# Second-layer expert up products in plain fp32 instead of three split products, with longer rings

**Profile.** One profiled execution on the slowest core, in us unless ns is written; L12 is line 12 of the kernel. 1 busy time (PEld: TensorE's weight loads), 2 busy tenths in 40 slices (PEclk: granted clock), 3 DMA queues, 4 the chain that ended last, 5 costly groups with the idle time before them and its releaser, 6 DMA issues. The chain is left out here.

```text
span 1238.7 us, 21772 instructions
## 1 busy us (share of the span) xinstructions
PE 1004.7 (81%) x6457; PEld 874.1 (71%) x6457; DVE 813.1 (66%) x2614; ACT 697.0 (56%) x1313; POOL 638.7 (52%) x811
## 2 busy tenths in 40 slices
PE   3278678799999986789999979889999999987740
PEld 3277668588888875467778768778888888876630
DVE  6999887156755845457884686886655764764428
ACT  5245644947665555588886538593464634642214
POOL 0376537777744676453736272315714775545540
PEclk9588989799999988889999989999999999989985
DMA  9273256245433427744422236346423355986547
GB/s 305 84 143 117 68 177 186 80 148 155 138 92 112 135 90 230 234 112 143 155 73 80 81 117 215 109 142 203 147 94 107 116 176 182 312 302 207 186 157 231
DMA packets 114459, 190.15 MB, mean 154 GB/s; under 512 B 18008, under 2 KB 75368, under 8 KB 113640
## 3 DMA queue, kind: packets, MB, share of 16 engines
q1 hardware_dynamic: 96168, 151.17, 40.3%
q0 software_dynamic: 18176, 37.60, 8.8%
HBM read 130.92 MB, written 68.40 MB: 161 GB/s over the span
## 5 line engine op out<-in xcount | busy, mean ns | idle before, releaser
L1262 POOL DMA_INDIRECT ys<-yo,yidx x312 | 309.5, 992 | 335.7 <-DVE yo L2249 164.0
L1038 POOL DMA_INDIRECT xs<-zp,sli x256 | 259.3, 1013 | 182.4 <-DVE sli L1853 107.8
L1289 PEld LDWEIGHTS bank<-ew,hid 128*128 128x128 f32 x1248 | 158.8, 201 | 25.1 <-ACT hid L1689 11.0
L1289 PE MATMUL bank<-ew,hid 128*128 128x129 f32 (+1 forms) x1248 | 164.6, 285 | 14.5 <-ACT hid L1689 7.9
L1289 PE MATMUL bank<-lf,hid 128*128 128x128 f32 x1024 | 124.7, 282 | 14.6 <-DVE hid L2353 12.9
L1289 PEld LDWEIGHTS bank<-lf,hid 128*128 128x128 f32 x1024 | 122.0, 198 | 19.7 <-DVE hid L2353 9.7
L1698 ACT ACTIVATE hid<-bank,ew 128x256 f32<-128x256 f32 (+1 forms) x108 | 59.7, 568 | 114.7 <-PE bank L1281 91.8
L1279 PE MATMUL bank<-xhi,ew 128*128 128x256 f32 (+1 forms) x216 | 77.4, 358 | 23.2 <-DMA ew<-wall 13.8
L1476 PE MATMUL bank<-xt,ew 128*128 128x256 f32 (+1 forms) x216 | 80.4, 505 | 18.9 <-ACT hid L1689 7.1
L2244 DVE TENSOR_TENSOR yo<-bank,ew 128x258 f32<-128x258 f32 x78 | 31.2, 422 | 88.2 <-PE bank L1289 46.7
L2249 DVE TENSOR_TENSOR yo<-bank,ew 128x256 f32<-128x256 f32 (+1 forms) x54 | 29.2, 541 | 74.2 <-PE bank L1289 60.8
(11 more groups left out here) (369 smaller groups left out, 2413.7 us busy)
## 6 DMA issues: line engine op xcount, KB each, us to landing
ew<-wall SPq DMA_DIRECT2D x54, 706.0 KB
ew<-wall SPq DMA_DIRECT2D x54, 322.5 KB
xg<-xs SPq DMA_DIRECT2D x48, 260.0 KB
yy<-ys SPq DMA_DIRECT2D x8, 1032.0 KB
yy<-ys SPq DMA_DIRECT2D x8, 1024.0 KB, 5.9
xg<-xs SPq DMA_DIRECT2D x60, 130.0 KB
ys<-yo,yidx POOLq DMA_INDIRECT x312
xs<-sel_in SPq DMA_DIRECT2D x32, 130.0 KB, 3.1
```

Of the source, the lines that this page charges most:

```text
L1038: g.indirect_dma_start(xs[SET_OF[layer][b]], bass.IndirectOffsetOnAxis(ap=sli[:, c, t:t + 1], axis=0), zp[:, n % ZR, k, :], None).then_inc ...
L1262: g.indirect_dma_start(ys[q], bass.IndirectOffsetOnAxis(ap=yidx[:, u % 4, j:j + 1], axis=0), yo[:, u % 2, j, 0:w], None).then_inc(ysd[u % ...
L1289: ins = mm(bank[:, o * n:(o + 1) * n], hid[:, h, j * P:(j + 1) * P], w(k), start=(k == 0), stop=(k == len(slots) - 1))
```

**Timings so far.**

| what | value |
| --- | --- |
| time before, median of 3 | 1231.24 us (1230.9 to 1235.54) |
| the profiled execution's own time | 1240.56 us |
| its span in the profile | 1238.7 us |
| TensorE (PE) busy | 1004.7 us, 81% of the span |
| VectorE (DVE) busy | 813.1 us, 66% |
| ScalarE (ACT) busy | 697.0 us, 56% |
| GpSimd (POOL) busy | 638.7 us, 52% |
| DMA moved | 190.15 MB, mean 154 GB/s |
| mean granted TensorE clock | 0.927 of full speed |
| layer 1's expert tiles, first and last up product | 773 to 1193 us |
| splitting of weights, first and last | 77 to 348 us |

**Task.**

```python
p1 = einsum('btd,ndh->nbth', x, rw1) + rb1      # 8 experts, d = 128, h = 256
p2 = einsum('btd,ndh->nbth', x, rw2) + rb2      # the up products
glu = silu(p1) * p2
routed_all = einsum('nbth,nhd->nbtd', glu, rw3) + rb3
routed = sum(weights[..., None] * take(routed_all, top-2 indices))
```

**Patch.** The layer-1 up product becomes one plain fp32 matmul on weights loaded unsplit from the input and on rows kept in `xt`, the buffer that layer 0 uses too. The split into `xhi` and `xlo` goes, with one VectorE subtraction for each tile, and so do the 8 chunks that split expert weights (`NW_CHUNKS` falls from 13 to 5). The up weights of an expert take 512 instead of 1024 columns. The rings grow: weights 3 to 5, results 2 to 3, index sets 4 to 8. The durations of the scheduler and all its offsets are new, so the order of stages on every engine can differ; nothing else in the stages changes.

```diff
-ER = 3
+ER = 5
+YR = 8
+YO = 3
...
-NW_CHUNKS = E + NS + 3
+NW_CHUNKS = NS + 3
...
-        "X1": "PE .6 ACT .6 DVE .83", "E1u": "PE 2.98 ACT 1.28 DVE 1.4", ...
+        "X1": "PE .6 ACT .6 DVE .22", "E1u": "PE 3.6 ACT 1.28 DVE 1.4", ...
...
-PULL = {"start": -2703.1, "rows": 1399.92, ...
+PULL = {"start": -539.5, "rows": 5243.6, ...
...
+                if e == "PE" and p in ("start", "norm", "route", "prep", "att", "mlp"):
+                    us *= 1.08
...
-W1UP, W1REST = 1024, 256 + 128 + 4
+W1UP, W1REST = 512, 256 + 128 + 4
...
-        xhi, xlo = sb("xhi", [P, 2, C], F32R), sb("xlo", [P, 2, C], F32R)
+        xt = sb("xt", [P, 2, C])
-        yo = sb("yo", [P, 2, 4, YW])
-        yidx = sb("yidx", [P, 4, 4], I32)
+        yo = sb("yo", [P, YO, 4, YW])
+        yidx = sb("yidx", [P, YR, 4], I32)
...
-                if k <= E:
-                    sp.dma_start(wall[1][k - 1, :, 0:C], hi).then_inc(raw_out, 16)
-                    sp.dma_start(wall[1][k - 1, :, C:2 * C], lo).then_inc(raw_out, 16)
...
+                    for q, name in enumerate(("r1", "r2")):
+                        sp.dma_start(wall[1].rearrange("e p w -> p e w")[:, :, 2 * P * q:2 * P * q + 2 * P],
+                                     wpack[:, PACK[name]:PACK[name] + HC * E, :].rearrange("p (e k) n -> p e (k n)", k=HC)).then_inc(w3_out, 16)
...
-                    up = ew[:, u % ER, 0:W1UP].bitcast(F32R)
+                    up = ew[:, u % ER, 0:W1UP]
                     for k in range(2):
                         for m in range(2):
-                            q = 2 * m + k
-                            fill(s, i, three(take(s, i, 2 * k + m)[:, 0:n], blk(up, q), blk(up, 4 + q), xhi[:, u % 2, 0:n],
-                                             xlo[:, u % 2, 0:n]), 2 * k + m)
+                            fill(s, i, mm(take(s, i, 2 * k + m)[:, 0:n], blk(up, 2 * m + k), xt[:, u % 2, 0:n], start=True, stop=True),
+                                 2 * k + m)
...
-                        a_(xhi[:, u % 2, 0:n], bank[:, 0:n], ACT.Copy).then_inc(empty, 1)
+                        a_(xt[:, u % 2, 0:n], bank[:, 0:n], ACT.Copy).then_inc(empty, 1)
...
-                        v.tensor_tensor(xlo[:, u % 2, 0:n], bank[:, 0:n], xhi[:, u % 2, 0:n].bitcast(F32), ALU.subtract).then_inc(empty, 1)
                     dve.wait_ge(xg_in[u % XR], 16 * (u // XR + 1))
-                    if u >= 4:
-                        dve.wait_ge(ysd[u % 2], sent_before(u - 2, u % 2))
+                    if u >= YR:
+                        k = (u - YR) % YO
+                        dve.wait_ge(ysd[k], sent_before(u - YR + 1, k))
...
-                    if u >= 2:
-                        dve.wait_ge(ysd[u % 2], sent_before(u, u % 2))
+                    if u >= YO:
+                        dve.wait_ge(ysd[u % YO], sent_before(u, u % YO))
```

More of the change, by code:

```diff
@@ L77, in sent_before @@
 def sent_before(u, k):
-    return sum(16 * rows_of(*TILES[v]) // P for v in range(k, u, 2))
+    return sum(16 * rows_of(*TILES[v]) // P for v in range(k, u, YO))
 def tile_stage(kind, u):
@@ L125 @@
         "SU": "PE 1.56 ACT .69 DVE .75", "SD": "PE 3.74 DVE .69", "SS": "SP 1.4", "U1": "PE .86 ACT .6", "D1": "PE 3.74 DVE .69",
[1 row of a table removed]
[1 row of a table added]
 HALF = {"LX": "SP .5", "X0": "PE .38 ACT .56 DVE .22", "E0u": "PE 1.03 ACT .84", "E0d": "PE 1.06 DVE .43 POOL 2.3",
-        "X1": "PE .38 ACT .38 DVE .55", "E1u": "PE 1.62 ACT .84 DVE .87", "E1d": "PE 1.06 DVE .42 POOL 2.3"}
+        "X1": "PE .38 ACT .38 DVE .22", "E1u": "PE 1.92 ACT .84 DVE .87", "E1d": "PE 1.06 DVE .42 POOL 2.3"}
 HALF = {s: tuple(zip(w.split()[::2], map(float, w.split()[1::2]))) for s, w in HALF.items()}
@@ L146 @@
 ENGINES = ("PE", "DVE", "ACT", "POOL", "SP")
[L148 to L153, removed]
+PULL = {"start": -539.5, "rows": 5243.6, "late": 4402.02, "rest": -2636.49, "norm": -531.36, "route": 3279.94,
+        "prep": 3441.65, "split": -2943.58, "att": 1043.5, "mlp": 1996.85, "lambda": -3538.03, "gamma": 112.52,
+        "again": -668.11, "dot": -3268.08, "spill": 6430.93, "tails": 3839.85, "tables": 462.03, "weights": -7509.68,
+        "lx": 2199.96, "lw": -7669.48, "x": -291.34, "up": 5503.74, "down": 2112.57, "load1": -4530.15,
+        "yl": -2495.19, "comb": -2593.13, "turn": -1071.93, "rank": 2835.26, "lru": -240.3, "mlp1": 975.26,
+        "shared": 2824.33, "yf": -1973.47, "fin": -2873.77, "out": -2104.4}
 OVERLAP = {"PE": 0.2, "DVE": 0.09, "ACT": 0.11, "POOL": 0.0}
@@ L307, in needs @@
         out += [(("W3", (1,)), "SP"), (("WR", (0,)), "SP")] if u == 0 else []
-        out += [(("WS", (NW_CHUNKS - 1,)), "SP")] if u == BASE[NSETS] else []
     elif s in ("X0", "X1"):
         out = {"PE": [(("LX", i), "SP")], "ACT": [(tile_stage("Eu", u - 2), "PE")] if u >= 2 else [],
-               "DVE": [(tile_stage("Ed", u - 4), "POOL")] if u >= 4 else []}[e]
-        out = out + ([(("WS", (NW_CHUNKS - 1,)), "SP")] if on == ("X1", "DVE") else [])
+               "DVE": [(tile_stage("Ed", u - YR), "POOL")] if u >= YR else []}[e]
+        pass
     elif s in ("E0u", "E1u") and e == "PE":
-        out = [(("LW", i), "SP"), (tile_stage("X", u), "ACT" if s == "E0u" else "DVE")]
+        out = [(("LW", i), "SP"), (tile_stage("X", u), "ACT")]
     elif s in ("E0u", "E1u") and e == "ACT":
@@ L318, in needs @@
         out = {"PE": [(tile_stage("Eu", u), "ACT" if s == "E0d" else "DVE")],
-               "DVE": [(tile_stage("Ed", u - 2), "POOL")] if u >= 2 else [], "POOL": [(tile_stage("X", u), "DVE")]}[e]
+               "DVE": [(tile_stage("Ed", u - YO), "POOL")] if u >= YO else [], "POOL": [(tile_stage("X", u), "DVE")]}[e]
     elif on == ("WL", "SP"):
@@ L665, in fused_kernel @@
         xg = sb("xg", [P, XR, 4, XW])
-        before1 = ctx.enter_context(ExitStack())
-        xt, staged = sb("xt", [P, 2, C], scope=before1), sb("staged", [P, 2, C], scope=before1)
-        before1.close()
-        xhi, xlo = sb("xhi", [P, 2, C], F32R), sb("xlo", [P, 2, C], F32R)
+        xt = sb("xt", [P, 2, C])
         hid = sb("hid", [P, HD + HE, C])
-        yo = sb("yo", [P, 2, 4, YW])
-        yidx = sb("yidx", [P, 4, 4], I32)
+        yo = sb("yo", [P, YO, 4, YW])
+        yidx = sb("yidx", [P, YR, 4], I32)
         one = sb("one", [P, 80])
@@ L705, in fused_kernel @@
         aw = sb("aw", [P, 136 + 384], scope=first)
+        staged = sb("staged", [P, 2, C], scope=first)
         wo = sb("wo", [P, P], scope=first)
@@ L789, in fused_kernel @@
         idx_ready = sem("idx_ready")
-        ysd = [sem(f"ysd{k}") for k in range(2)]
+        ysd = [sem(f"ysd{k}") for k in range(YO)]
         margin, w0_th = sem("margin"), sem("w0_th")
@@ L839, in outputs_done @@
         def outputs_done(eng, q):
-            for k in range(2):
+            for k in range(YO):
                 eng.wait_ge(ysd[k], sent_before(BASE[q] + NTILE[q], k))
@@ L863, in raw_weights @@
                 sp.wait_ge(bias_col, 1) if k == 1 else sp.wait_ge(raw_out, 32 * (k - 1))
-                if k <= E + NS:
-                    for q, name in enumerate(("r1", "r2") if k <= E else ("s1", "s2")):
-                        o = PACK[name] + HC * (k - 1 if k <= E else k - 1 - E)
+                if k <= NS:
+                    for q, name in enumerate(("s1", "s2")):
+                        o = PACK[name] + HC * (k - 1)
                         sp.dma_start(blocks[:, HC * q:HC * q + HC, :], wpack[:, o:o + HC, :]).then_inc(raw_in, 16)
-                elif k == E + NS + 1:
+                elif k == NS + 1:
                     sp.dma_start(blocks, wpack[:, PACK["m1w1"]:PACK["m1w1"] + MC, :]).then_inc(raw_in, 16)
@@ L875, in split_weights @@
                 hi, lo = raw_hi_.bitcast(F32), raw_lo_.bitcast(F32)
-                if k <= E:
-                    sp.dma_start(wall[1][k - 1, :, 0:C], hi).then_inc(raw_out, 16)
-                    sp.dma_start(wall[1][k - 1, :, C:2 * C], lo).then_inc(raw_out, 16)
[L879 to L882, removed]
+                n, o, z = ((C, 0, 1024), (C, C, 1024 + C), (C, 2048, 2816), (2 * P, 2560, 3328))[k - 1]
+                sp.dma_start(wl1[:, o:o + n], hi[:, 0:n]).then_inc(raw_out, 16)
+                sp.dma_start(wl1[:, z:z + n], lo[:, 0:n]).then_inc(raw_out, 16)
             def downs_in(h):
@@ L926, in load_weights @@
                     sp.wait_ge(w2_out, 64)
-                    sp.wait_ge(w3_out, 80)
-                if u == BASE[NSETS]:
-                    sp.wait_ge(raw_out, 32 * (NW_CHUNKS - 1))
+                    sp.wait_ge(w3_out, 112)
                 if u >= ER:
@@ L987, in _ @@
                     sp.wait_ge(dot_ready, B)
+                    sp.wait_ge(raw_out, 32 * (NW_CHUNKS - 1))
                     sp.wait_ge(w2_ready, 2)
@@ L1261, in _ @@
                     for j in range(rows_of(q, t) // P):
-                        g.indirect_dma_start(ys[q], bass.IndirectOffsetOnAxis(ap=yidx[:, u % 4, j:j + 1], axis=0),
-                                             yo[:, u % 2, j, 0:w], None).then_inc(ysd[u % 2], 16)
```

(16 more changed lines are left out.)

**Estimate beforehand.** TensorE was taken to set the time in layer 1's tiles: 14 us more there, 15 to 25 us won back between 200 and 775 us, some 3 us in the opening, about -9 us in sum, so 1222 us (1196 to 1250).

**After the run.** New time over old: 1.0123, so slower.

The changed kernel is slower: 1251.95 us, the median of 4 runs (1244.03 to 1256.68), beside 1233.39 us for the kernel before (1230.9 to 1247.5). The ratio is 1.0123, with a 95% interval from 1.0085 to 1.0162.

What follows compares the result with a forecast made beforehand.

Steps and rivals of the forecast that it cites:

- an order made from better durations: Between 200 and 775 us, with longer result rings and fewer splits, wins back 15 to 25 of 69 us idle TensorE.
- The fp32 passes: In layer 1's up products, plain fp32 instead of three fp32r passes adds some 40 us of TensorE work.
- the 117 us of the three passes: TensorE time of layer 1's three fp32r passes before: 199.9 us of expert matmuls, of which down products cover 82.9.
- the 160: Layer 1's 216 plain fp32 up products take about 160 us, priced from layer 0's 108 in 80.4 us.
- The idle time given back: TensorE's 13.8 us weight waits should go; VectorE's waits, 24.1 us for index and 31.3 for result slots, block TensorE's queue.
- the stretch of layer 1's tiles: From 775 to 1197 us: TensorE idle falls from 51 to about 25 us, and the stretch grows by 14 us.
- The rival for slower: Stage dependencies hold the idle time, 40 us of fp32 passes stay, less 13.8 us weight waits: about 1257 us; chance 0.36.

**Why the prediction was wrong.**

The main cause of the outcome is the new order of stages that the host's scheduler made, not the new arithmetic. With all of the change but its order, that is with the stages of every engine (and the PSUM banks handed out with them) in the order of the kernel before, the kernel took 1219.64 us, 1.4% less than before (ratio 0.9860, interval 0.9813 to 0.9907). In the new order it took 1251.95 us (1.0123). The order alone costs 32 us; by the ratios to the kernel before, each timed beside it, 1.0123 over 0.9860, or 2.7%.

- **The order was counted as a gain.** The prediction let "an order made from better durations" win back, with longer result rings and fewer splits, 15 to 25 us of the 69 us in which TensorE is idle between 200 and 775 us. This is the step that failed. In the trace of the changed kernel TensorE is idle there for 75 us; with the old order put back, for 59. Nothing in the profile of before supported the step: the trace shows one order, and says nothing of another. In the old order TensorE is busy for 895 of the 974 us from 200 to 1174 us, so what it waits early is missing at the end. Two places were shown by moving a few stages in the new order. One addition of bias rows on GpSimd, put ahead of ten scatters, took a wait of 15.3 us down to 2.3 us and the time to 1241.52 us. At the end, row loads put ahead of weight loads took TensorE's waits for rows from 13.7 us to 4.9 us and the time to 1246.28 us. Both together gave 1236.02 us, and by the ratios to the kernel before their gains add up to about half of what the order costs. The cause of the other half stays open.
- **How a strict queue makes an order expensive.** The bias addition had nothing to do with the scatters ahead of it, and the row loads needed nothing of the weight slots ahead of them. They waited because each engine and the load queue take their work in the order given. The Trainium skill, "Perfetto Trace Analysis", section "Tensor Engine Instruction (MATMUL, LD_WEIGHTS)", calls VectorE, ScalarE and GpSimd strict FIFOs; this case's trace agrees for VectorE and GpSimd, with the bias addition starting at 331.25 us, right behind the tenth scatter, and VectorE idle for 14.1 us until it was done.
- **The fp32 passes were priced too high.** The prediction put 40 us of TensorE work on them, 160 less 117. Measured in the old order, with three fp32r passes on the same weights in their place, TensorE is busy for 1002.1 us instead of 1025.4: the passes add 23.3 us, of which 13.75 us reach the end (1205.89 to 1219.64 us). One part of the error is the price taken from layer 0, where 108 products cover 80.4 us: layer 1's 216 products cover 146.7 us, not 160. The other is the 117 us of the three passes. It is what is left when the down products' 82.9 us are taken from 199.9, and so leaves out all time in which up and down products overlap, while the 160 keeps it. Counted the same way, in the two runs in the old order, three passes cover 127.8 us and plain fp32 147.5.
- **The idle time given back was about right, in the old order only.** The prediction had TensorE's idle time fall by 44 to 54 us, the order included. In the traces it is 234 us before, 193 us with the new rings, loads and arithmetic in the old order, and 221 us in the new order: 41 us go, and the new order brings 28 of them back (the traced run of before lay some 7 us above its median). In the stretch of layer 1's tiles the prediction let it fall from 51 us to 25, and with the old order it is 21 (414 us, 393 busy). In time, with three fp32r passes and the old order, the kernel is 29.4 us faster than before (ratio 0.9758, interval 0.9712 to 0.9804).
- **The rival for slower was half right, and its 1257 us is near the measured time by luck.** It said that little idle time goes because dependencies between stages hold it. In the new order that is so, for only 13 of 234 us went; but the old order shows that the change can free 41. It then blamed 40 us of fp32 passes that stay on the path. In the new order, with three fp32r passes put back, the kernel still took 1245.46 us.

Without the new order, the prediction's 1222 us lies within 3 us of the measured 1219.64 us. That too is partly luck, for two errors of opposite sign met: it counted a gain for the order that is not in this run, and it put the passes at 40 us of TensorE time instead of 23.3.

**What to carry to other kernels.**

When a change of arithmetic or buffers comes with a freshly searched order of work, time the two apart: run the new stages in the old order first. The profile of before can price durations and waits, but not an order that it has not seen, and an order found on a host model can lose more than the change itself gains. In a kernel whose busiest engine is busy for four fifths of the time, look in the new trace for single long waits of that engine, and for a queue in which a job that needs nothing stands behind one that waits for a slot.

**What the hardware showed that was not expected.**

One plain fp32 product of 512 rows costs only about a fifth more TensorE time than three fp32r passes. From the start of the first to the start of what follows, four products of 512 rows take 3.44 us in the changed kernel (1122.81 to 1126.25 us). With three passes each they took 2.83 us in the kernel before, at a granted clock of 1.00 in both places:

```profile
1039.90 0.48 PE L1279 MATMUL bank<-xhi,ew 128*128 128x512 f32 x1
...
1042.73 1.05 PE L1289 MATMUL bank<-ew,hid 128*128 128x128 f32 x8
```

The runs of the changed kernel line up with their mean granted TensorE clock: 1244.03 us at 0.935 of full speed, 1248.95 at 0.933, 1254.94 at 0.924 and 1256.68 at 0.923. In the new order's thin stretch from 570 to 760 us the granted clock was 0.94 in the trace of its fastest run, and 0.88 to 0.90 in the four traces of the same order with a few stages moved or with three fp32r passes. It was 0.97 in the old order, where TensorE was busier there (174.8 us instead of 161 to 162). With the bias addition moved, it was 0.50 from 700 to 710 us, the lower of the clock's two levels, after TensorE had been busy for 7.6 of the 10 us before. What lowers it in single runs was not tested. With both stages moved, the slowest of twelve runs (1245.79 us) had 0.933, so the clock does not tell everything.
